# A graph layer whose aggregations run over the normalised tokens in 512-wide transposed sums, with the weight products after them

## What was changed

Layer by weights is made associative the other way: (adj @ hn) @ W in place of adj @ (hn @ W). The normalised tokens hn are kept as hn_hi and hn_lo, not turned, and are the stationary operand; adjT and e move 512 columns wide, so that the sums come out transposed, for 512 rows at a time (4 blocks). The two accumulators of each kind are then split into a high and a low part, and serve as stationary operand of the products with the weights (`conv_product`, `att_product`). The score's left and right terms come from small fp32 products of the turned tokens with W_sa times a_sa. The mask is a multiply and minimum by VectorE on whole pairs of 512 x 2 elements, e_hi is made by VectorE, the row sums of e are added up on VectorE, leaky ReLU is an activation on ScalarE, and the clearing of e is gone. The att pass runs LEAD = 4 pairs behind the adj pass. The loop on the device is unrolled. The removed code is the kernel above; the core of what is new:

```diff
-    GROUP = 4
-    RB = 2
-    ROWS = RB * P
-    TB = 2
-    TW = TB * P
-    RING = 4
+    W = 512
+    RB = W // P
+    BLOCKS = N // W
+    GROUPS = JB // RB
+    PAIR = 2
+    PAIRS = JB // PAIR
+    ALL = BLOCKS * PAIRS
+    LEAD = 4
+    STAGE = 2
+    ADJT_RING = LEAD + 2
+    E_RING = 4
+    SPLIT_RING = 3
+    E_AHEAD = 2
+    CONV_AT = 1
+    ATT_AT = LEAD + 1
...
+        conv_out, att_out = bank[6], bank[7]
+        left_out, own_out = bank[2], bank[3]
...
+        @block.gpsimd
+            def normalise(g):
+                pool.wait_ge(rstd_ready, g + 1)
+                if g >= 2:
+                    pool.wait_ge(xn_turned, DC * (g - 1))
+                    pool.wait_ge(hn_hi_ready, g - 1)
+                    pool.wait_ge(hn_lo_ready, g - 1)
+                for r in range(RB // 2, RB):
+                    b = g * RB + r
+                    last = nc.gpsimd.tensor_scalar(xn[:, g % 2, r, :], x_sb[:, b, :], rstd[:, b:b + 1],
+                                                   neg_mean_rstd[:, b:b + 1], ALU.mult, ALU.add)
+                last.then_inc(xn_pool_ready, 1)
+            def low_part(q):
+                pool.wait_ge(e_hi_ready, q + 1)
+                if q >= SPLIT_RING:
+                    pool.wait_ge(att_passed, q - SPLIT_RING + 1)
+                nc.gpsimd.tensor_tensor(e_lo[:, q % SPLIT_RING], e[:, q % E_RING],
+                                        e_hi[:, q % SPLIT_RING].bitcast(f32),
+                                        ALU.subtract).then_inc(e_lo_ready, 1)
+            def finish(s, r):
+                k = RB * s + r
+                pool.wait_ge(tanh_ready, k + 1)
+                nc.gpsimd.tensor_scalar(mixed[:, r, :], mixed[:, r, :], 0.5, 0.5, ALU.mult,
+                                        ALU.add).then_inc(sig_ready, 1)
+                pool.wait_ge(sig_ready, k + 1)
+                nc.gpsimd.tensor_tensor(mixed[:, r, :], mixed[:, r, :], x_sb[:, k, :],
+                                        ALU.add).then_inc(y_ready, 1)
...
+        @block.scalar
+            def hidden_hi(g):
+                act.wait_ge(xn_dve_ready, g + 1)
+                act.wait_ge(xn_pool_ready, g + 1)
+                nc.scalar.activation(hn_hi[:, block_of(g), :], xn[:, g % 2, :, :], ACT.Relu).then_inc(hn_hi_ready, 1)
+            def take_hnT(g):
+                for c in range(DC):
+                    act.wait_ge(xn_turned, DC * g + c + 1)
+                    if g >= 1:
+                        act.wait_ge(own_done, g)
+                    nc.scalar.activation(hnT[:, c, :], hnT_out[c][:, :], ACT.Relu).then_inc(hnT_ready, 1)
+            def take_adj(m):
+                act.wait_ge(pair_turned, m + 1)
+                if m >= ADJT_RING:
+                    act.wait_ge(adj_passed, m - ADJT_RING + 1)
+                    act.wait_ge(e_ready, m - ADJT_RING + 1)
+                nc.scalar.activation(adjT[:, m % ADJT_RING], staged[m % STAGE], ACT.Copy).then_inc(adjT_ready, 1)
+            def exponential(q):
+                s, u = divmod(q, PAIRS)
+                g = u // 2
+                act.wait_ge(left_ready, max(g, s) + 1)
+                act.wait_ge(own_ready, g + 1)
+                if q >= E_RING:
+                    act.wait_ge(e_lo_ready, q - E_RING + 1)
+                    act.wait_ge(e_summed, q - E_RING + 1)
+                for b in range(PAIR):
+                    t = u * PAIR + b
+                    nc.scalar.activation(e[:, q % E_RING, b, :], left_all[:, s * W:(s + 1) * W], ACT.Prelu,
+                                         bias=own[:, t, RIGHT:RIGHT + 1], alpha=SLOPE).then_inc(leaky_ready, 1)
+                for b in range(PAIR):
+                    act.wait_ge(leaky_ready, PAIR * q + b + 1)
+                    last = nc.scalar.activation(e[:, q % E_RING, b, :], e[:, q % E_RING, b, :], ACT.Exp, scale=-1.0)
+                last.then_inc(exp_ready, 1)
+            def take_adj_sums(s):
+                act.wait_ge(adj_passed, PAIRS * (s + 1))
+                if s >= 1:
+                    act.wait_ge(conv_done, RB * s)
+                for c in range(DC):
+                    nc.scalar.activation(adj_sum_hi[:, c, :], adj_acc[c][:, :], ACT.Copy).then_inc(adj_sum_hi_ready, 1)
+            def take_att_sums(s):
+                act.wait_ge(att_passed, PAIRS * (s + 1))
+                if s >= 1:
+                    act.wait_ge(att_done, RB * s)
+                for c in range(DC):
+                    nc.scalar.activation(att_sum_hi[:, c, :], att_acc[c][:, :], ACT.Copy).then_inc(att_sum_hi_ready, 1)
+            def squash(s, r):
+                act.wait_ge(mixed_ready, RB * s + r + 1)
+                nc.scalar.activation(mixed[:, r, :], mixed[:, r, :], ACT.Tanh, scale=0.5).then_inc(tanh_ready, 1)
+            for m in range(2, ALL + LEAD + RB + 2):
+                s, u = divmod(m, PAIRS)
+                if 3 <= m + 1 < ALL:
+                    take_adj(m + 1)
+                if u == 0 and 1 <= s <= BLOCKS:
+                    take_adj_sums(s - 1)
+                if u == LEAD and 1 <= s <= BLOCKS:
+                    take_att_sums(s - 1)
+                q = m - (LEAD - E_AHEAD)
+                if q < ALL:
+                    exponential(q)
+                if m == 5:
+                    weights_hi()
+                if u == RB + CONV_AT and 1 <= s <= BLOCKS:
+                    gate_exponential(s - 1)
+                s, r = divmod(m - ATT_AT, PAIRS)
+                if 1 <= s <= BLOCKS and r < RB:
+                    squash(s - 1, r)
...
+        @block.vector
+            def mask(q):
+                m = q
+                dve.wait_ge(exp_ready, q + 1)
+                dve.wait_ge(adjT_ready, m + 1)
+                nc.vector.scalar_tensor_tensor(e[:, q % E_RING], adjT[:, m % ADJT_RING].bitcast(f32), F32_MAX,
+                                               e[:, q % E_RING], ALU.mult,
+                                               ALU.min).then_inc(e_ready, 1)
+            def high_part(q):
+                dve.wait_ge(e_ready, q + 1)
+                if q >= SPLIT_RING:
+                    dve.wait_ge(att_passed, q - SPLIT_RING + 1)
+                nc.vector.tensor_copy(e_hi[:, q % SPLIT_RING], e[:, q % E_RING]).then_inc(e_hi_ready, 1)
+            def add_up(q):
+                dve.wait_ge(e_ready, q + 1)
+                if q % PAIRS == 0:
+                    if q:
+                        dve.wait_ge(e_total_ready, q // PAIRS)
+                    nc.vector.tensor_copy(e_sum[:, :, :], e[:, q % E_RING]).then_inc(e_summed, 1)
+                else:
+                    dve.wait_ge(e_summed, q)
+                    nc.vector.tensor_tensor(e_sum[:, :, :], e_sum[:, :, :], e[:, q % E_RING],
+                                            ALU.add).then_inc(e_summed, 1)
+            def low_adj_sums(s):
+                for c in range(DC):
+                    dve.wait_ge(adj_sum_hi_ready, DC * s + c + 1)
+                    nc.vector.tensor_tensor(adj_sum_lo[:, c, :], adj_acc[c][:, :],
+                                            adj_sum_hi[:, c, :].bitcast(f32),
+                                            ALU.subtract).then_inc(adj_sum_lo_ready, 1)
+            def low_att_sums(s):
+                for c in range(DC):
+                    dve.wait_ge(att_sum_hi_ready, DC * s + c + 1)
+                    nc.vector.tensor_tensor(att_sum_lo[:, c, :], att_acc[c][:, :],
+                                            att_sum_hi[:, c, :].bitcast(f32),
+                                            ALU.subtract).then_inc(att_sum_lo_ready, 1)
+            def take_conv(s, r):
+                dve.wait_ge(conv_done, RB * s + r + 1)
+                dve.wait_ge(b_all_ready, 1)
+                if s >= 1:
+                    dve.wait_ge(mixed_ready, RB * (s - 1) + r + 1)
+                nc.vector.tensor_tensor(conv[:, r, :], conv_out[:, 0:CAT], b_all[:, :],
+                                        ALU.add).then_inc(conv_ready, 1)
+            def scales(s):
+                dve.wait_ge(att_done, RB * s + 1)
+                nc.vector.tensor_scalar(den[:, :], att_out[:, D:D + RB], DEN_EPS, None, ALU.add).then_inc(den_ready, 1)
+                dve.wait_ge(den_ready, s + 1)
+                nc.vector.reciprocal(inv_den[:, :], den[:, :]).then_inc(inv_den_ready, 1)
+                dve.wait_ge(inv_den_ready, s + 1)
+                nc.vector.tensor_tensor(att_scale[:, :], gate[:, :, 0], inv_den[:, :],
+                                        ALU.mult).then_inc(att_scale_ready, 1)
+            def blend(s, r):
+                dve.wait_ge(att_done, RB * s + r + 1)
+                dve.wait_ge(conv_gated, RB * s + r + 1)
+                dve.wait_ge(att_scale_ready, s + 1)
+                if s >= 1:
+                    dve.wait_ge(stored[r], 16 * s)
+                nc.vector.scalar_tensor_tensor(mixed[:, r, :], att_out[:, 0:D], att_scale[:, r:r + 1],
+                                               conv[:, r, 0:D], ALU.mult, ALU.add).then_inc(mixed_ready, 1)
```

(216 more changed lines are left out.)

918 lines of the change are left out of this document (252 added, 666 removed).

## The computation

```python
h0 = jnp.maximum(_layernorm(x), 0.0)
def layer(x, adj, W_sa, a_sa, W_gcnb, b_gcnb, Wa, ba, Wb, bb):      # x is h0 here
    type_sum = adj @ x
    attn_a = sigmoid(concatenate([type_sum, x], axis=1) @ Wa.T + ba)
    attn_b = sigmoid(concatenate([type_sum, x], axis=1) @ Wb.T + bb)
    h = x @ W_sa
    scores = (h @ a_sa[0, :D])[:, None] + (h @ a_sa[0, D:])[None, :]
    e = where(adj != 0, exp(-leaky_relu(scores, 0.01)), 0.0)
    x_a = (e / (sum(e, axis=1, keepdims=True) + 1e-05)) @ h
    x_b = adj @ (x @ W_gcnb) + b_gcnb
    return sigmoid(attn_a * x_a + attn_b * x_b)
out = x + layer(h0, adj, ...)
```

## Where the time went without the edit

| | before |
|---|---|
| median of the runs | 223.4 us (223.39 to 228.47) |
| span of the profiled execution | 224.4 us |
| TensorE busy | 209.4 us, 93%, 1817 matmuls |
| VectorE busy | 183.2 us, 82% |
| ScalarE busy | 157.1 us, 70% |
| GpSimd busy | 144.7 us, 64% |
| chain that ended last, by engine | PE 89%, DMA 4%, DVE 4% |
| HBM read / written | 19.80 MB / 2.10 MB |

### One profiled run, no edit

How to read it: one execution, slowest core, us unless ns; L and a number is a source line. 1 busy time by engine, 2 the same in 40 slices (tenths; PEclk the granted TensorE clock), 3 DMA queues, 4 the chain that set the end, 5 groups by cost and what they waited for, 6 DMA issues and landing times.

```text
span 224.4 us, 5502 instructions
## 1 busy us (share of the span) xinstructions
PE 209.4 (93%) x1817; PEld 206.4 (92%) x1817; DVE 183.2 (82%) x404; ACT 157.1 (70%) x349; POOL 144.7 (64%) x176
## 2 busy tenths in 40 slices
PE   7268998999999999999999999999999999999990
PEld 6258998999999999999999999999999999999990
DVE  3178887878998998799789978997999799879425
ACT  2333679879978677878786977788778767787602
POOL 2343317219867669866975897589569956986650
PEclk9966999999999999999999999999999999999999
DMA  5596000233333322730463055207331631100011
GB/s 133 176 374 229 4 0 0 90 97 100 93 101 103 106 73 81 221 110 9 123 204 93 0 151 176 93 0 227 100 93 47 207 105 61 47 3 0 0 50 47
DMA packets 14165, 22.05 MB, mean 98 GB/s; under 512 B 1093, under 2 KB 5833, under 8 KB 14153
## 3 DMA queue, kind: packets, MB, share of 16 engines
q1 hardware_dynamic: 13712, 21.76, 30.6%
q10 hardware_dynamic: 440, 0.14, 0.2%
HBM read 19.80 MB, written 2.10 MB: 98 GB/s over the span
## 4 chain that ended last, share of the span: by engine, by line
PE 89%; DMA 4%; DVE 4%; issue 1%; SPq 1%; ACT 0%; DVEq 0%; ACTq 0%
PE bank L909 14%; PE bank L915 14%; PE bank L910 14%; PE bank L917 14%; PE bank L916 13%; PE bank L849 11%; PE bank L886 7%; DMA a_all<-in_L_gnn_a_sa_dram 4%; PE bank L829 1%; DVE dot_junk L728 1%; PE bank L873 1%; DVE hnT_lo L609 1%; DVE mixed L705 0%; SPq L265 0%; DVE stats L590 0%
## 5 line engine op out<-in xcount | busy, mean ns | idle before, releaser
L347 POOL TENSOR_TENSOR e_lo<-e,e_hi 128x512 fp32r<-128x512 f32 x64 | 86.2, 1347 | 44.8 <-ACT e_hi L475 44.6
L634 DVE SCALAR_TENSOR_TENSOR score<-neg_sl,own 128x256 f32 (+1 forms) x128 | 83.2, 688 | 0.0
L915 PE MATMUL bank<-h_hi,e_hi 128*128 128x258 f32 x256 | 72.6, 284 | 0.0
L917 PE MATMUL bank<-h_hi,e_lo 128*128 128x258 f32 x256 | 72.2, 282 | 0.0
L916 PE MATMUL bank<-h_lo,e_hi 128*128 128x256 f32 x256 | 71.9, 281 | 0.0
L909 PE MATMUL bank<-g_hi,adjT 128*128 128x258 f32 x256 | 69.7, 293 | 0.0
L910 PE MATMUL bank<-g_lo,adjT 128*128 128x258 f32 x256 | 67.3, 283 | 0.0
L646 DVE COPY_PREDICATED e<-bank,score 128x512 f32<-128x512 uint16 x64 | 48.3, 755 | 15.8 <-ACT adjT L470 15.6
L470 ACT ACTIVATE adjT<-bank 128x512 fp32r<-128x512 bf16 x64 | 38.1, 595 | 31.4 <-PE bank L917 30.5
L460 ACT ACTIVATE score<-score,own 128x256 f32<-128x256 f32 x128 | 57.7, 501 | 0.9 <-DVE score L634 0.7
L916 PEld LDWEIGHTS bank<-h_lo,e_hi 128*128 128x128 f32 x256 | 48.6, 190 | 0.0
(11 more groups left out here) (74 smaller groups left out, 230.5 us busy)
## 6 DMA issues: line engine op xcount, KB each, us to landing
adj_sb<-in_adj_dram SPq DMA_DIRECT2D x32, 512.0 KB, 3.9
out_dram<-y SPq DMA_DIRECT2D x7, 256.0 KB, 2.2
x_sb<-in_x_dram SPq DMA_DIRECT2D x3, 512.0 KB, 11.6
x_sb<-in_x_dram SPq DMA_DIRECT2D x2, 256.0 KB, 2.9
w_sa_sb<-in_L_gnn_W_sa_dram SPq DMA_DIRECT2D x1, 256.0 KB, 6.8
a_all<-in_L_gnn_a_sa_dram SPq DMA_DIRECT2D x1, 256.0 KB, 9.8
w_cat<-in_L_gnn_W_gcnb_dram SPq DMA_DIRECT2D x1, 256.0 KB, 9.9
out_dram<-y SPq DMA_DIRECT2D x2, 128.0 KB, 1.7
```

What stands on the lines that cost most here:

```text
L347: nc.gpsimd.tensor_tensor(e_lo[:, t % RING], e[:, t % ERING], e_hi[:, t % RING].bitcast(f32), ALU.subtract).then_inc(e_lo_ready, 1)
L634: last = nc.vector.scalar_tensor_tensor(score[:, t % RING, b, :], neg_sl[:, rows], own[:, j, RIGHT99:RIGHT99 + 1], neg_sl01[:, rows], ALU. ...
L915: nc.tensor.matmul(att_acc[r][:, 0:SUM], hi, h_hi[:, j, :], start=first, stop=False)
L917: last = nc.tensor.matmul(att_acc[r][:, 0:SUM], lo, h_hi[:, j, :], start=False, stop=final)
```

## On the chip

New time over old: 1.369, so slower.

| | before | after |
|---|---|---|
| median of four runs each | 225.9 us (223.4 to 228.5) | 306.5 us (306.1 to 309.2) |
| ratio after / before | | 1.369, 95% interval 1.355 to 1.383 |
| span of the profiled execution | 224.4 us | 304.9 us |
| mean granted clock of TensorE | 0.982 | 0.869 |

What follows compares the result with a forecast made beforehand. TensorE was taken to bound the kernel: 33 us start + (182 - 4) of TensorE work + 11 at the boundaries + 9 at the end = 231 us, range 221 to 242.

Steps and rivals of the forecast that it cites:

- the new block boundaries: Three boundaries without double-buffered accumulators: 3.3 us each plus half a us for the att sums, 11 us in all.
- the start of TensorE's full stream: Start: first group at 12 us, then a chain of 5 to 6 us per group; full speed from about 33 us.
- 182 us of work: TensorE's whole stream after the change: sums 138 us, weight products 23, transposes about 21; before it was 198.
- the slower side: Whole kernel: slower by over 2%, chance 0.62; within 2% 0.25, faster by over 2% 0.13.
- The saving on the sums: Sum stage: 1280 sums of 0.12 us (154 us) become 640 of 0.215 (138 us); TensorE's stream 16 us less.
- The transposes: TensorE's transposes, claimed to stay at about 21 us.
- The weight products: The 192 weight products stay 192 (23 us) but move behind the sums.
- The half a us for the attention sums: Block boundaries: half a us for the att sums, on top of 3.3 us, at each of three boundaries.
- VectorE as a second bound: Second candidate for the bound: VectorE at 3 to 4.8 us a pair plus 1.3 of block work, against TensorE's 5.7.
- The end: Behind TensorE: grows from 7 to some 12 us, four row blocks one by one through one bank and GpSimd.

## Afterwards

### Why the forecast named the right side and missed 75 us

**The main cause.** The kernel lost 52 of its 80 us in the main loop, 38 as TensorE's idle time and 14 as matmuls at half clock, neither of which the loop of before had at all. They come from the order in which ScalarE, VectorE and TensorE hand work to each other at the ends of the 512-row blocks, and from VectorE standing still beside GpSimd. It was shown by runs: moving the tanh one step back took 14.5 us from the span, taking the adj sums before the end of the block 6.8 more (of which 1.6 are a start that was earlier by chance), and cutting GpSimd's subtraction to an eighth of its columns, on top of those and of a filled start, another 18.8. In that last pair of runs TensorE's waits for what VectorE makes fell from 22.6 to 9.9 us, and its waits for the subtraction itself were only 1.5, so it was mainly VectorE standing still that cost.

**The step that failed.** The forecast priced what the new block boundaries give back at 11 us, and put the start of TensorE's full stream at 33 us. These two terms miss 62 of the 74 us between its sum and the span. Its 182 us of work are told here less the 4 inside the start and the 3 behind the last sum:

| term, us | forecast | measured |
|---|---|---|
| start, until TensorE's full stream | 33 | 53.6 |
| TensorE's work up to the last attention sum | 175 | 183.1 |
| waits and half clock in it | 11 | 52.1 |
| behind the last attention sum | 12 | 16.1 |
| sum | 231 | 304.9 |

All four errors have the same sign. The forecast named the slower side by a margin of under 8 us, less than each of its two failed terms was wrong by, so the right side is owed in part to luck.

**The saving on the sums was 6 us and not 16.** The forecast read that a matmul of 258 columns starts every 0.12 us, 12 ns more than its columns need, and then left those 12 ns out for 512 columns: it took 0.215 us. The trace has 0.23, 17 ns over the columns. So 1280 x 0.12 = 153.6 us became 640 x 0.23 = 147.2. The Trainium skill, TensorE: Matmul & The Clock Gate, "Back-to-back issue gap", gives an isolated gap of columns / 2.4 GHz + 2.5 ns, 216 ns for 512, and a sustained spacing of 131 ns; the trace has more than either. The transposes were over-priced, at 0.66 us for the 8 of a pair; 0.43 was measured up to the first sum behind them, and 0.51 with the longer spacing that follows.

**The weight products left the start, and it did not get shorter.** The forecast kept them at 23 us on either side of the balance and let the start shrink in return, to 33 us. Before, they did fill the start: from 20 us to its end at 49.2 TensorE was busy for 28.6 of 29.2 us, and it started 181 of the 192 products there. Without them another bound came up, the chain of the token groups. So the main loop, which TensorE bounds, got 19.8 us of weight products and 2.7 us of one-column row sums with nothing in return. That is more than the whole saving there: sums and transposes of the main loop fell from 169.6 to 156.0 us by their plain spacings, and its work as a whole rose to 183.1.

**The start: forecast 33 us, measured 53.6.** The forecast let the first token group be done at 12 us and then took 5 to 6 us four times. The first group's transposes began at 14.2 us, and from each group's to the next one's, the last time to the main loop's, it took 9.1, 9.7, 9.6 and 11.0 us. Two things made them long. One is the clock: from 27 to 54 us the granted clock was 0.50, with TensorE 75% busy, and the own products (the small fp32 products for the scores) took 3.58 us a group against 1.90 in the first. With dummy transposes in the gaps the clock was 0.84 from 27 to 49 us, the main loop began 6.3 us earlier, and the kernel was 7.6 us faster. The forecast had priced each item at the clock of before without asking whether a sparse start keeps it. The Trainium skill, TensorE: Matmul & The Clock Gate, "What's actually happening", says that the throttled state is the default and activity releases it; the filled start agrees.

The clock is under a third of the 20.6 us, though. In the filled start a group still took 8.1 to 8.5 us. The timelines of the changed kernel show why: VectorE's program takes the own products of one group before it normalises the next, so that the groups follow each other and do not overlap.

```profile
31.09 0.17 DVE L456 COPY own<-bank 128x8 f32<-128x8 f32 x1 [4.88 <-PE bank L636]
31.64 0.90 DVE L442 TENSOR_SCALAR xn<-x_sb,rstd,neg_mean_rstd 128x256 f32<-128x256 f32 x2
33.07 1.94 PE L625 MATMUL bank<-ident,xn 128*128 128x128 f32 x8 [0.57 <-DVE xn L442]
37.05 3.58 PE L636 MATMUL bank<-v_cols,hnT 128*128 128x4 f32 x16 [2.04 <-ACT hnT L315]
40.66 0.17 DVE L456 COPY own<-bank 128x8 f32<-128x8 f32 x1 [5.28 <-PE bank L636]
42.65 1.94 PE L625 MATMUL bank<-ident,xn 128*128 128x128 f32 x8 [0.57 <-DVE xn L442]
```

VectorE stands idle for 4.88 and 5.28 us before it may normalise. No run changed this order, so what it costs is not shown.

**The boundaries: forecast 11 us in all.** The mechanism was named, that the next sums wait for ScalarE's adjT copy, two copies and a subtraction; it was sized at 3.3 us by adding durations as if ScalarE and VectorE were free (those that it names add up to 3.0). The waits were 6.9, 6.1 and 6.1 us. The half a us for the attention sums was right, at 0.4. Another 17 us were waits inside the blocks, for the blends and for the products behind the adj sums, for which it had no term. In the four steps of a block with an attention product ScalarE's program had the tanh behind the exponentials, and so it waited for the blend of VectorE, which itself waited for the next exponentials. The ring took 7.0 us a turn where TensorE needs 5.8. With the tanh issued one step later those turns took 5.8 us, and the second and third boundary's wait fell from 6.1 to 3.0. What the forecast left out was what stands in front of an instruction on its own engine.

**After each wait, half clock.** The forecast had no term for it. After the second boundary, 512 columns took 0.43 us instead of 0.23, and the clock was half for 5.7 us of work. In the whole main loop half clock added 14.0 us; its mean granted clock was 0.93.

**VectorE as a second bound: half right.** The forecast sized VectorE by mean durations, 3 to 4.8 us a pair and 1.3 of block work, set it beside TensorE's 5.7, and gave it no term in the sum. The means were right (mask 1.48, e_sum 1.52, e_hi 0.72, together 3.7 us), but a mean hides when the time is lost. Where an operation was held, it was not slowed a little but waited until GpSimd's had ended: an addition of 8 elements took 2.12 us, and at most 0.20 with GpSimd's subtraction cut to an eighth. It struck where the chain was tight, at the gating before the first blend of a block (3.06 us for four scalings instead of 1.14), which made TensorE wait 2.3 to 2.4 us there in each of the first three blocks (0.4 to 0.5 with the small subtraction), and at the first boundary, where GpSimd has the weights to split as well: mask, e_sum and e_hi took 7.45 us together there, against 3.1 in an undisturbed step. The Trainium skill, SBUF — State Buffer, "Who interferes with whom", says that a VectorE operation with at most one SBUF input outside the 2-port modes does not contend with GpSimd, and that the shared port pair is an exclusive lock. The trace agrees with the lock; operations that read PSUM kept their times (the addition onto conv 0.42 us with and without). The first scaling has one SBUF input and was held all the same, 2.28 us instead of 0.35, so by that section it would have run in a 2-port mode; no trace here shows the mode.

**The end: forecast 12 us behind the sums, measured 16.1, against 5.6 before.** The four row blocks go one at a time through one accumulator bank, the last three at 2.2 us each, with the clock at half from 293.5 us on. No experiment aimed at this; with the tanh later, the sums earlier, the start filled and the subtraction small it was 16.1 us too.

**What is left.** With all these edits together (the tanh later, the adj sums earlier, the start filled and the subtraction cut) the kernel still took 263.2 us, 37 us of span above the kernel before: 0.6 less in the start, 12.4 more of work, 14.5 idle or added by half clock in the main loop, and 10.5 at the end. That is read from the trace of that run and was not tested further. So even with most waits gone, none of these kernels reached the old time.

### What to carry to other kernels

When work moves from one stage to another, price it by what bounds both: a stage that TensorE fills has a chain of other work underneath, and taking TensorE's work out gives back only what that chain allows, here nothing. In a software-pipelined schedule, write down for each engine what stands before an instruction in program order, and look for rings between two engines' queues; here one consumer issued one step later broke one and cost nothing at the end (16.0 us behind the sums against 16.1). Price a stage with thin TensorE work at half clock as well as at full, since here its granted clock was 0.50. And price VectorE operations that read SBUF beside GpSimd as possible waits for its whole operation, not as a mean.

### What the runs showed of the hardware

- A matmul of 512 fp32r columns starts every 0.23 us at full clock, against 0.213 for 512 columns at 2.4 GHz; at half clock every 0.427, which is 512 columns at 1.2 GHz.
- An fp32 product with few moving columns is not cheap: with a stationary operand of 128 x 128, a pass with one column or with four starts every 0.112 us at full clock and every 0.213 at half clock, nearly as far apart as 258 columns (0.12), and each such fp32 product appears as two passes (64 records for the 32 products of four columns).
- A VectorE addition from and to SBUF of 8 elements a partition took 2.12 us beside a GpSimd operation of 2.38 us that had begun 0.29 us before, and both ended together. GpSimd was held as well: its subtraction of 512 columns for the low part of a weight took 2.25 us between VectorE's long operations at the first boundary, and 1.29 us where VectorE stood idle (with GpSimd's other subtraction cut).
- Adding 63 transposes to TensorE's thin start shortened it by 6.3 us, through the clock: it was 0.84 from 27 to 49 us instead of 0.50, and the own products took 1.95 us a group instead of 3.58.
